# A three-pass graph block: f16 halves of the normalised rows stored by the first pass and loaded by the second, with two slots for the edges

## The chip, the cores and the metric

The kernel runs on one NeuronCore of a Trainium2 chip. It is written engine by engine: TensorE (PE, matrix products and transposes into PSUM), VectorE (DVE), ScalarE (ACT), GpSimd (POOL) and SyncE (SP, which here only starts transfers) each run a list of their own, and wait for one another through semaphores. The metric is the device time of one execution in microseconds.

## The reference

```python
xn = _layernorm(x, axis=-1)                                  # 10000 x 512, f32
x = x + gnn(xn, edges, W, b) + mix(xn[None], ...)[0]
x = x + ffn(_layernorm(x, axis=-1)[None], ...)[0]

# gnn: 2500 edges and one loop per row
h = xn @ W;  norm = deg_inv_sqrt[src] * deg_inv_sqrt[dst]
out = segment_sum(h[src] * norm[:, None], dst) + b
# mix: 8 heads of 64, 32 slices per head
x_mid = xn @ W_in + b_in;  q = softmax(x_mid @ Wq, over slices);  k = softmax(x_mid @ Wk, over rows)
out = (q @ (k.T @ (x_mid @ Wv))) @ W_out + b_out
# ffn: 8 experts of 32, each row uses its best two
```

The softmax of k runs over all 10,000 rows, so its maximum per column is known only when every row has been seen. That is why x is gone over more than once.

## The kernel before

Rows are worked on in 79 tiles of 128 (the last has 16), the 2500 edges in 20 tiles. After `prepare` (weights into f16 halves, degrees) come three passes over the rows, with `fold` (the small products that join the second pass's result to the third pass's weights) between the second and the third. Each pass is a block: all engines meet at its end. An f32 operand of a product is held as two f16 parts, its high half (the value rounded to f16) and its low half (what is left), and a product is the sum of three: high with high, low with high, high with low.

The order of the work in a pass is written out by hand. `over_tiles(engine, X, [(offset, body), ...])` (line 81) makes an engine's list: in step s it runs each body, in the order given, for tile s + offset. What is between the engines are waits for counters, so the order inside one engine is fixed, and an engine that waits holds back everything behind it. A tile with `t.base % 4 == 0` brings an edge tile along.

First pass (line 419), for each tile: SP loads x; VectorE makes mean and variance (L553, L560); POOL makes the reciprocal deviation (L502 to L506); VectorE normalises (L547); TensorE transposes the f32 rows, four blocks (L736); ScalarE copies the PSUM result as the high half (L691) and VectorE subtracts it for the low half (L565); TensorE makes h with 12 products (L726) and the logits of q and k with 12 more (L747). ScalarE scales h (L710) and VectorE adds its self loop into x (L668), both of which SP stores. Logits of k stay in SBUF as `k_logits`; q goes through a softmax over VectorE, ScalarE (L696) and POOL (L512), is transposed by TensorE (L759) and kept as halves (L701, L616). TensorE's order in one step is

```python
over_tiles(pe, X, [(0, h_product), (-3, q_transposes), (1, transposes), (0, qk_product)])
```

Second pass (line 768), for each tile: POOL has first reduced the column maximum over the partitions (L831); then POOL subtracts it from k (L865), ScalarE takes the exponent and the high half (L939, L946), VectorE the low half (L906). x is loaded from its input again, normalised by VectorE (L886), and split by ScalarE (L954) and VectorE (L896). TensorE sums k.T with x in six products, and k's columns in four of one column (L984, L988). For an edge tile POOL gathers 128 rows of h (L843), TensorE adds up those with one target (L1001), ScalarE scales them into a message (L963), and POOL adds the message into `y_table` (L856). There is one buffer each for the gathered rows, the PSUM sum and the message; a message waits for the scatter before it to land.

## Time and profile before

| what | value |
|---|---|
| median of 3 runs | 1181.92 us (1180.94 to 1183.99) |
| the profiled execution's own time | 1182.19 us |
| its span, first to last instruction | 1180.4 us |
| TensorE busy | 1029.1 us, 87% |
| VectorE busy | 980.6 us, 83% |
| GpSimd busy | 627.8 us, 53% |
| ScalarE busy | 580.8 us, 49% |
| DMA, mean over the span | 121 GB/s |

By the span's clock `prepare` runs to 41 us, the first pass to 521, the second to 726, `fold` to 753, the third pass to the end. A busy share is a mean over stages with different limits, so it is read stage by stage. Matmuls overlap in the pipeline: how long one takes is less telling than how far apart two start. Idle time of an engine is shown with the engine or transfer that ended it.

### The profile page before, as it was taken

Reading aid. Unit: us, or ns where it says so; the run is one execution under the profiler, and the core shown is the slowest. Engines: PE = TensorE matmul, PEld = TensorE weight load, DVE = VectorE, ACT = ScalarE, POOL = GpSimd, SP = SyncE. Lnnn points to the kernel's source line nnn. Section 1 sums busy time; section 2 is a strip of 40 time slices with the busy share of each in tenths; the row PEclk is TensorE's granted clock in tenths of the full one; section 3 lists DMA queues with packets and bytes.
Section 4 is the critical chain, followed back from the end, with each engine's and each line's share of the span. In section 5 each row is a group of like instructions: output and inputs, shape, how many; then the busy total and the mean of one; then the engine's idle time right before and its main releaser. Section 6 shows DMA issues by size and latency. Waiting matters only on the chain. (4 is left out here: it accounts for less than half of the span.)

```text
span 1180.4 us, 23824 instructions
## 1 busy us (share of the span) xinstructions
PE 1029.1 (87%) x5891; PEld 582.8 (49%) x5891; DVE 980.6 (83%) x2443; ACT 580.8 (49%) x1289; POOL 627.8 (53%) x1142
## 2 busy tenths in 40 slices
PE   3299999999999999955777776599999999999983
PEld 3155555555555555522333334266666666666651
DVE  4588888888888888856999995557998988999987
ACT  2233333333333333324666662377777777777762
POOL 4133333333333333325777773167788888788883
PEclk9599999999999999977999998899999999999998
DMA  3143443343333333323677667222333333333212
GB/s 82 40 137 138 145 136 142 137 138 136 136 136 138 137 142 137 120 93 105 179 185 189 175 174 203 57 64 79 106 108 107 106 109 99 107 107 108 73 55 90
DMA packets 94190, 143.22 MB, mean 121 GB/s; under 512 B 22362, under 2 KB 27529, under 8 KB 94129
## 3 DMA queue, kind: packets, MB, share of 16 engines
q1 hardware_dynamic: 83440, 132.01, 33.9%
q0 software_dynamic: 5120, 10.50, 4.5%
q10 hardware_dynamic: 5568, 0.02, 0.3%
q8 instruction: 23, 0.38, 0.1%
q14 instruction: 39, 0.31, 0.1%
HBM read 75.41 MB, written 66.99 MB: 121 GB/s over the span
## 5 line engine op out<-in xcount | busy, mean ns | idle before, releaser
L710 ACT ACTIVATE a_h<-ap_h,hcoef 128x512 f32<-128x512 f32 x79 | 54.3, 687 | 316.4 <-PE ap_h L726 316.4
L512 POOL TENSOR_TENSOR a_q<-a_q,a_total 128x256 f32<-128x256 f32 x79 | 48.8, 618 | 167.7 <-DVE a_total L612 167.1
L726 PE MATMUL ap_h<-w_hi,a_xT_hi 128*128 128x512 f16 x316 | 120.8, 382 | 1.4 <-DVE a_xT_lo L565 1.4
L1459 PE MATMUL cp_z<-k_logits 128*128 128x264 f16 x948 | 120.8, 278 | 0.0
L726 PE MATMUL ap_h<-w_hi,a_xT_lo 128*128 128x512 f16 x316 | 120.7, 382 | 0.0
L726 PE MATMUL ap_h<-w_lo,a_xT_hi 128*128 128x512 f16 x316 | 120.5, 381 | 0.0
L747 PE MATMUL ap_qk<-w_hi,a_xT_lo 128*128 128x512 f16 x316 | 119.8, 379 | 0.0
L747 PE MATMUL ap_qk<-w_hi,a_xT_hi 128*128 128x512 f16 x316 | 119.8, 379 | 0.0
L747 PE MATMUL ap_qk<-w_lo,a_xT_hi 128*128 128x512 f16 x316 | 119.8, 379 | 0.0
L1490 PE MATMUL cp_o<-k_logits 128*128 128x512 f16 x474 | 115.2, 379 | 0.0
L1438 PE MATMUL cp_a<-k_logits,qT_hi 128*128 128x512 f16 x316 | 107.6, 384 | 7.7 <-PEq L1103 7.7
L1732 POOL TENSOR_TENSOR k_logits<-k_logits 128x512 f32<-128x512 f32 x79 | 108.4, 1372 | 1.6 <-ACT c_x L1579 1.5
L668 DVE SCALAR_TENSOR_TENSOR a_x<-a_h,dinv,a_x 128x512 f32<-128x512 f32 x79 | 59.4, 752 | 59.2 <-ACT a_h L710 59.1
L1459 PEld LDWEIGHTS cp_z<-k_logits 128*128 128x128 f16 x948 | 93.3, 98 | 14.2
L984 PE MATMUL bp_g<-b_x_hi,b_k_hi 128*128 128x512 f16 (+1 forms) x158 | 60.0, 380 | 39.3 <-DVE b_k_lo L906 39.3
L502 POOL TENSOR_SCALAR a_var<-a_mv 128x1 f32<-128x1 f32 x79 | 15.5, 197 | 145.8 <-DVE a_mv L560 126.9
L865 POOL TENSOR_TENSOR b_k<-k_logits,b_kmax_all 128x256 f32<-128x256 f32 (+1 forms) x79 | 81.0, 1033 | 17.8 <-DVE b_k_lo L906 10.3
L896 DVE TENSOR_TENSOR b_x_lo<-b_xn,b_x_hi 128x512 f16<-128x512 f32 (+1 forms) x79 | 74.2, 939 | 15.1 <-ACT b_x_hi L954 11.9
L1557 DVE SCALAR_TENSOR_TENSOR c_x<-c_x,c_mean,k_logits 128x512 f32<-128x512 f32 x79 | 80.8, 1023 | 4.6 <-issue 2.8
L1505 DVE SCALAR_TENSOR_TENSOR k_logits<-cp_a,m_unscale,c_y 128x512 f32<-128x512 f32 x79 | 59.2, 749 | 15.1 <-PE cp_a L1438 7.0
L1490 PEld LDWEIGHTS cp_o<-k_logits 128*128 128x128 f16 x474 | 46.4, 98 | 47.4
L954 ACT ACTIVATE b_x_hi<-b_xn 128x512 f16<-128x512 f32 (+1 forms) x79 | 49.4, 626 | 38.2 <-DVE b_xn L886 38.0
(267 smaller groups left out, 2795.3 us busy)
## 6 DMA issues: line engine op xcount, KB each, us to landing
a_x<-in_x SPq DMA_DIRECT2D x78, 256.0 KB, 2.6
h_table<-a_h SPq DMA_DIRECT2D x78, 256.0 KB, 2.0
y_table<-a_x SPq DMA_DIRECT2D x78, 256.0 KB, 2.0
b_x<-in_x SPq DMA_DIRECT2D x78, 256.0 KB, 2.8
c_y<-y_table SPq DMA_DIRECT2D x78, 256.0 KB, 2.7
out_x<-k_logits SPq DMA_DIRECT2D x78, 256.0 KB, 2.0
k_logits<-in_L_mix_W_in SPq DMA_DIRECT2D x2, 1024.0 KB, 6.1
g<-in_dst SPq DMA_DIRECT2D x19, 64.0 KB, 2.9
```

Source lines behind the costliest of these rows:

```text
L668: nc.vector.scalar_tensor_tensor(xb[:, t.slot(X), :], hb[:, t.slot(R), :], keep.dinv[:, bass.ds(t.n, 1)], xb[:, t.slot(X), :], ALU.mult, A ...
L726: last = nc.tensor.matmul(ps_h[:, b, :], xs[:, b, k * P:(k + 1) * P], ws[:, k, D:2 * D], start=(k == 0 and n == 0), stop=(k == KD - 1 and ...
L747: last = nc.tensor.matmul(ps_qk[:, b, :], xs[:, b, k * P:(k + 1) * P], ws[:, k, 0:D], start=(k == 0 and n == 0), stop=(k == KD - 1 and n = ...
L865: nc.gpsimd.tensor_tensor(kb[0:r, t.slot(X), :], keep.k[0:r, t.n, :], kmax_all[0:r], ALU.subtract).then_inc(less_ok, 1)
L896: nc.vector.tensor_tensor(xs_lo[0:r, b, :], xn[0:r, t.slot(X), :], xs_hi[0:r, t.slot(X), :], ALU.subtract).then_inc(x_lo_ok, 1)
L984: last = nc.tensor.matmul(ps_g[:, c, :], ks[:, cols], xs, start=(t.j is None and t.base == 0 and n == 0), stop=(t.j is None and t.base == ...
L1438: last = nc.tensor.matmul(ps_a[:, b, :], qs[:, t.n, c * P:(c + 1) * P], ms[:, c, :], start=(c == 0 and n == 0), stop=(c == 1 and n == 2))
L1459: last = nc.tensor.matmul(ps_z[:, 0:ZC], xs[:, b, k * P:(k + 1) * P], ws[:, k, :], start=False, stop=(k == KD - 1 and n == 2))
L1490: last = nc.tensor.matmul(ps_o[:, b, :], hs[:, b, c * P:(c + 1) * P], ws[:, c, :], start=False, stop=(c == 1 and n == 2))
L1505: nc.vector.scalar_tensor_tensor(x1[:, q, :], ps_a[:, b, :], f.m_unscale[:], yb[:, t.slot(Y), :], ALU.mult, ALU.add, accum_out=sum1[:, q:q ...
L1557: nc.vector.scalar_tensor_tensor(x2[:, q, :], x2[:, q, :], mean2[:, q:q + 1], f.gain[:], ALU.subtract, ALU.mult).then_inc(sem["gained_ok"], 1)
L1732: nc.gpsimd.tensor_tensor(x1[:, q, :], x1[:, q, :], f.offset[:], ALU.add).then_inc(sem["offset_ok"], 1)
```

## The change

First pass. The normalised row tile `xn` is split before it is transposed: ScalarE makes the high half, VectorE the low half, both f16 in SBUF (`x16`). SP stores the pair to a new table in memory, `x16_table`, one transfer of 256 KB a tile. TensorE transposes the two f16 halves, eight blocks, into an f16 PSUM tile, and ScalarE copies all 1,024 columns to SBUF (`xT`). Mean and deviation are no longer kept for later, so POOL's copy of the mean goes. The f16 identity for the transposes is made in `prepare` instead of in `fold`.

```diff
+                def store_halves(t):
+                    r, b = t.rows(), t.slot(R)
+                    sp.wait_ge(x_lo_ok, t.n + 1)
+                    sp.dma_start(x16_table[bass.ds(t.n * P, r), :], x16[0:r, b].rearrange("p a n -> p (a n)")
+                                 ).then_inc(x16_out[b], 16)
+
...
-                over_tiles(sp, X, [(3, load), (1, load_targets), (0, store)])
+                over_tiles(sp, X, [(3, load), (1, load_targets), (1, store_halves), (0, store)])
```

```diff
                 def low_half(t):
-                    dve.wait_ge(xT_hi_ok, t.n + 1)
+                    dve.wait_ge(x_hi_ok, t.n + 1)
                     b = t.slot(R)
-                    nc.vector.tensor_tensor(xT_lo[:, b, :], ps_x[:, b, :], xT_hi[:, b, :], ALU.subtract
-                                            ).then_inc(xT_lo_ok, 1)
+                    nc.vector.tensor_tensor(x16[:, b, 1, :], xn[:], x16[:, b, 0, :], ALU.subtract
+                                            ).then_inc(x_lo_ok, 1)
...
-                over_tiles(dve, X, [(1, norm), (-2, totals), (0, find_earlier), (-1, bias_q), (-2, reciprocals),
-                                    (-1, bias_k), (0, distance_to_spare), (-1, row_max), (2, statistics),
-                                    (0, distance_if_before), (-1, less_max), (-1, column_max),
+                over_tiles(dve, X, [(1, norm), (-2, totals), (0, find_earlier), (-1, bias_q), (1, low_half),
+                                    (-2, reciprocals), (-1, bias_k), (0, distance_to_spare), (-1, row_max),
+                                    (2, statistics), (0, distance_if_before), (-1, less_max), (-1, column_max),
                                     (0, target_or_spare), (2, aggregate), (0, self_loop), (0, keep_target),
-                                    (1, low_half), (-3, low_q)])
+                                    (-3, low_q)])
```

```diff
                     b = t.slot(R)
+                    act.wait_ge(xn_ok, t.n + 1)
+                    if t.base >= R:
+                        act.wait_ge(xT_ps, t.n + 1 - R)
+                        act.wait_ge(x16_out[b], 16 * t.uses(R))
+                    nc.scalar.activation(x16[:, b, 0, :], xn[:], ACT.Copy).then_inc(x_hi_ok, 1)
+
+                def transposed(t):
+                    b = t.slot(R)
                     act.wait_ge(xT_ps, t.n + 1)
                     if t.base >= R:
                         act.wait_ge(qk_ps, t.n + 1 - R)
-                    nc.scalar.activation(xT_hi[:, b, :], ps_x[:, b, :], ACT.Copy).then_inc(xT_hi_ok, 1)
+                    nc.scalar.activation(xT[:, b], ps_x[:, b], ACT.Copy).then_inc(xT_ok, 1)
...
-                over_tiles(act, X, [(0, h_rows), (-3, high_q), (1, high_half), (-1, exponent)])
+                over_tiles(act, X, [(1, high_half), (-3, high_q), (0, h_rows), (1, transposed), (-1, exponent)])
```

```diff
                     b = t.slot(R)
-                    pe.wait_ge(xn_ok, t.n + 1)
+                    pe.wait_ge(x_lo_ok, t.n + 1)
                     if t.base >= R:
-                        pe.wait_ge(xT_lo_ok, t.n + 1 - R)
-                    for k in range(KD):
-                        last = nc.tensor.transpose(ps_x[:, b, k * P:(k + 1) * P], xn[:, b, k * P:(k + 1) * P],
-                                                   keep.ident[:])
+                        pe.wait_ge(xT_ok, t.n + 1 - R)
+                    for half in range(2):
+                        for k in range(KD):
+                            cols = slice(k * P, (k + 1) * P)
+                            last = nc.tensor.transpose(ps_x[:, b, half, cols], x16[:, b, half, cols], f.ident16[:])
                     last.then_inc(xT_ps, 1)
```

Second pass. The halves are loaded as they are, into eight slots; the normalisation and the split of x go. The subtraction of the maximum moves from POOL to VectorE. The reduction of the maximum over partitions, on POOL before, is done by TensorE and VectorE. Gathered rows, PSUM sums, messages and index columns have two slots each; a scatter waits for the landing of the one before it itself, and the message no longer does.

```diff
-        X, R = 4, 2
+        X, K, R = 8, 4, 2
...
                 def load(t):
                     if t.base >= X:
-                        sp.wait_ge(xn_ok, t.n + 1 - X)
-                    r = t.rows()
-                    sp.dma_start(xb[0:r, t.slot(X), :], x[bass.ds(t.n * P, r), :]).then_inc(x_in[t.slot(X)], 16)
+                        sp.wait_ge(g_ps, t.n + 1 - X)
+                    r, q = t.rows(), t.slot(X)
+                    sp.dma_start(xs[0:r, q].rearrange("p a n -> p (a n)"), x16_table[bass.ds(t.n * P, r), :]
+                                 ).then_inc(x_in[q], 16)
...
-                over_tiles(sp, X, [(2, load_targets), (5, load)])
+                        load_target_row(sp, etile(t), dst, dstrow, dstrow_in, t.base >= K, same_ok,
+                                        t.j is None and t.base // K == ETILES - 1)
+
+                over_tiles(sp, X, [(3, load_targets), (7, load)])
```

```diff
                 nc.gpsimd.memset(ones[:], 1.0).then_inc(ones_ok, 1)
-                nc.gpsimd.partition_all_reduce(kmax_all[:], keep.kmax[:], P, ROP.max).then_inc(kmax_ready, 1)
...
                 def scatter(t):
                     if not has_edges(t):
                         return
-                    j = etile(t)
+                    j, e = etile(t), eslot(t)
+                    if t.base >= R * K:
+                        pool.wait_ge(added, 16 * (j - 1))
+                    stand_alone(pool)
+                    nc.gpsimd.tensor_copy(dst_at[:, e:e + 1], keep.target[:, bass.ds(j, 1)]).then_inc(dst_at_ok, 1)
+                    pool.wait_ge(dst_at_ok, j + 1)
                     pool.wait_ge(msg_ok, j + 1)
-                    if t.base >= X:
+                    if t.base >= K:
                         pool.wait_ge(added, 16 * j)
-                    nc.gpsimd.tensor_copy(index[:, 1:2], keep.target[:, bass.ds(j, 1)]).then_inc(target_ok, 1)
-                    pool.wait_ge(target_ok, j + 1)
                     stand_alone(pool)
-                    pool.indirect_dma_start(y_table, bass.IndirectOffsetOnAxis(index[:, 1:2], 0), msg[:], None,
-                                            compute_op=ALU.add).then_inc(added, 16)
...
-                over_tiles(pool, X, [(2, gather), (3, less_max), (-4, scatter)])
+                    pool.indirect_dma_start(y_table, bass.IndirectOffsetOnAxis(dst_at[:, e:e + 1], 0), msg[:, e, :],
+                                            None, compute_op=ALU.add).then_inc(added, 16)
+
+                over_tiles(pool, X, [(3, gather), (-2, scatter)])
```

```diff
+                dve.wait_ge(kT_ps, 1)
+                nc.vector.tensor_reduce(kcol[:], ps_k[:, 0, 0:QC].rearrange("p (c n) -> p c n", c=2), AX.X, ALU.max
+                                        ).then_inc(kcol_ok, 1)
+                dve.wait_ge(kcol_ok, 1)
+                nc.vector.tensor_copy(kcolB[:], kcol[:].unsqueeze(2).to_broadcast([P, 2, P])).then_inc(kcolB_ok, 1)
+                dve.wait_ge(kmax_ps, 1)
+                nc.vector.tensor_copy(kmax_all[:], ps_k[:, 1, 0:QC]).then_inc(kmax_ready, 1)
+                dve.wait_ge(kmax_ready, 1)
+
+                def less_max(t):
+                    if t.base >= K:
...
-                                            ).then_inc(x_lo_ok, 1)
+                    nc.vector.tensor_tensor(kb[0:r, t.slot(K), :], keep.k[0:r, t.n, :], kmax_all[0:r], ALU.subtract
+                                            ).then_inc(less_ok, 1)
...
-                over_tiles(dve, X, [(0, low_x), (0, low_k), (2, norm), (1, same_target)])
+                over_tiles(dve, X, [(3, less_max), (1, low_k), (2, same_target)])
```

```diff
-                over_tiles(act, X, [(1, high_x), (1, high_k), (2, exponent), (-2, message)])
+                    if t.base >= R * K:
+                        act.wait_ge(added, 16 * (j - 1))
+                    nc.scalar.activation(msg[:, e, :], ps_e[:, e, :], ACT.Identity,
+                                         scale=keep.dst_dinv[:, bass.ds(j, 1)]).then_inc(msg_ok, 1)
+
+                over_tiles(act, X, [(2, exponent), (1, high_k), (-1, message)])
...
+                for c in range(2):
+                    last = nc.tensor.transpose(ps_k[:, 0, c * P:(c + 1) * P], keep.kmax[:, c * P:(c + 1) * P],
+                                               keep.ident[:])
+                last.then_inc(kT_ps, 1)
+                pe.wait_ge(kcolB_ok, 1)
+                for c in range(2):
+                    last = nc.tensor.matmul(ps_k[:, 1, c * P:(c + 1) * P], kcolB[:, c, :], keep.ident[:],
+                                            start=True, stop=True)
+                last.then_inc(kmax_ps, 1)
...
-                    pe.wait_ge(x_lo_ok, t.n + 1)
+                    q, r = t.slot(K), t.rows()
+                    pe.wait_ge(x_in[t.slot(X)], 16 * (t.uses(X) + 1))
```

```diff
-                    j = etile(t)
+                    j, e = etile(t), eslot(t)
                     pe.wait_ge(same_ok, j + 1)
-                    pe.wait_ge(hsrc_in, 16 * (j + 1))
-                    if t.base >= X:
-                        pe.wait_ge(msg_ok, j)
-                    nc.tensor.matmul(ps_e[:], same[:], hsrc[:], start=True, stop=True).then_inc(sum_ps, 1)
+                    pe.wait_ge(hsrc_in[e], 16 * (t.uses(R * K) + 1))
+                    if t.base >= R * K:
+                        pe.wait_ge(msg_ok, j - 1)
+                    nc.tensor.matmul(ps_e[:, e, :], same[:, e, :], hsrc[:, e, :], start=True, stop=True
+                                     ).then_inc(sum_ps, 1)
 
                 pe.wait_ge(ones_ok, 1)
-                over_tiles(pe, X, [(-1, products), (0, sum_edges)])
+                over_tiles(pe, X, [(0, products), (0, sum_edges)])
```

`fold` no longer makes the f16 identity and clears the first pass's semaphores as well as `prepare`'s (77 instead of 31). Some small buffers change their place.

What the lists look like, as the two programs have them. TensorE in the first pass, from the end of one `h_product` to the start of `qk_product` (ap_x is the PSUM tile of the transposes, ap_q that of q); before:

```order
L726 MATMUL ap_h<-w_lo,a_xT_hi 128x512
L759 MATMUL ap_q<-ident,a_q 128x128 [waits a_qT_lo_ok,a_q_ok]
L759 MATMUL ap_q<-ident,a_q 128x128
L736 MATMUL ap_x<-ident,a_xn 128x128 [waits a_xT_lo_ok,a_xn_ok]
L736 MATMUL ap_x<-ident,a_xn 128x128 x3
L747 MATMUL ap_qk<-w_hi,a_xT_hi 128x512 [waits a_k_ok,a_q_in_ok]
L747 MATMUL ap_qk<-w_hi,a_xT_lo 128x512
```

and now:

```order
L747 MATMUL ap_h<-w_lo,a_xT 128x512
L781 MATMUL ap_q<-ident,a_q 128x128 [waits a_qT_lo_ok,a_q_ok]
L781 MATMUL ap_q<-ident,a_q 128x128
L759 MATMUL ap_x<-ident,a_x 128x128 [waits a_xT_ok,a_x_lo_ok]
L759 MATMUL ap_x<-ident,a_x 128x128 x7
L769 MATMUL ap_qk<-w_hi,a_xT 128x512 [waits a_k_ok,a_q_in_ok]
L769 MATMUL ap_qk<-w_hi,a_xT 128x512
```

Four f32 transposes of `a_xn` that waited for the normalised rows became eight of the f16 pair (tile a_x, for x16), which wait for the low half; the place in the list is the same. The names a_xT stand for both halves now.

ScalarE in the first pass, one step in the part ahead of the loop; before:

```order
L701 ACTIVATE qT_hi<-ap_q 128x256 [waits a_q_ps]
L691 ACTIVATE a_xT_hi<-ap_x 128x512 [waits a_qk_ps,a_xT_ps]
L696 ACTIVATE a_q<-a_q,unscale 128x256 [waits a_less_ok]
L710 ACTIVATE a_h<-ap_h,hcoef 128x512 [waits a_y_ok,a_h_out1,a_h_ps]
L701 ACTIVATE qT_hi<-ap_q 128x256 [waits a_q_ps]
L691 ACTIVATE a_xT_hi<-ap_x 128x512 [waits a_qk_ps,a_xT_ps]
L696 ACTIVATE a_q<-a_q,unscale 128x256 [waits a_less_ok]
```

and now, two steps:

```order
L722 ACTIVATE qT_hi<-ap_q 128x256 [waits a_q_ps]
L731 ACTIVATE a_h<-ap_h,hcoef 128x512 [waits a_y_ok,a_h_out0,a_h_ps]
L712 ACTIVATE a_xT<-ap_x 128x1024 [waits a_qk_ps,a_xT_ps]
L717 ACTIVATE a_q<-a_q,unscale 128x256 [waits a_less_ok]
L705 ACTIVATE a_x<-a_xn 128x512 [waits a_x16_out0,a_xT_ps,a_xn_ok]
L722 ACTIVATE qT_hi<-ap_q 128x256 [waits a_q_ps]
L731 ACTIVATE a_h<-ap_h,hcoef 128x512 [waits a_y_ok,a_h_out1,a_h_ps]
L712 ACTIVATE a_xT<-ap_x 128x1024 [waits a_qk_ps,a_xT_ps]
L717 ACTIVATE a_q<-a_q,unscale 128x256 [waits a_less_ok]
```

The high half (L705) comes first in a step and reads SBUF; the copy of q's transposes (L722) now stands ahead of the rows of h (L731); the copy out of PSUM (L712) is 1,024 columns wide.

POOL at the start of the second pass (ISA with no operands is a change of its instruction set); before:

```order
L830 MEMSET b_ones 128x1
L831 ISA
L831 ISA b_kmax_all<-kmax 128x256
L865 ISA
L865 TENSOR_TENSOR b_k<-k_logits,b_kmax_all 128x256 [waits b_kmax_ready]
L840 COPY b_index<-src_t 128x1
L843 DMA b_hsrc<-h_table,b_index 128x512 [waits b_index_ok]
L865 TENSOR_TENSOR b_k<-k_logits,b_kmax_all 128x256 x3
L865 TENSOR_TENSOR b_k<-k_logits,b_kmax_all 128x256 [waits b_k_lo_ok]
L840 COPY b_index<-src_t 128x1 [waits b_sum_ps]
L843 DMA b_hsrc<-h_table,b_index 128x512 [waits b_index_ok]
L865 TENSOR_TENSOR b_k<-k_logits,b_kmax_all 128x256 [waits b_k_lo_ok] x3
```

and now:

```order
L856 MEMSET b_ones 128x1
L865 COPY b_src_at<-src_t 128x1
L868 DMA b_hsrc<-h_table,b_src_at 128x512 [waits b_src_at_ok]
L865 COPY b_src_at<-src_t 128x1
L868 DMA b_hsrc<-h_table,b_src_at 128x512 [waits b_src_at_ok]
L878 COPY b_dst_at<-target 128x1
L884 DMA y_table<-b_msg,b_dst_at 10128x512 [waits b_dst_at_ok,b_msg_ok]
L865 COPY b_src_at<-src_t 128x1 [waits b_sum_ps]
L868 DMA b_hsrc<-h_table,b_src_at 128x512 [waits b_src_at_ok]
L878 COPY b_dst_at<-target 128x1
L884 DMA y_table<-b_msg,b_dst_at 10128x512 [waits added,b_dst_at_ok,b_msg_ok]
```

The reduction and the two changes of the instruction set around it, and the subtractions, are gone; gathers run two edge tiles ahead of the scatters, and a scatter (L884) waits for `added`, the landing of the one before.

## Rows read from the trace of the kernel before

**Rows 1.** busy time by stage: us, each engine, clock, DMA share, GB/s
```profile
60.00:300.00 240.00, 240.00 (x1233) 124.58 (x1232) 210.40 (x602) 76.40 (x163) 79.56 (x193) 1.00 0.41 139
...
600.00:660.00 60.00, 45.82 (x285) 21.84 (x284) 60.00 (x89) 39.74 (x89) 45.90 (x54) 1.00 0.71 186
```

**Rows 2.** timeline, one tile of the first pass: start, us, engine, line, what
```profile
203.49 0.60 PE L736 MATMUL ap_x<-ident,a_xn 128*128 128x128 f32 x4
...
203.57 0.69 ACT L710 ACTIVATE a_h<-ap_h,hcoef 128x512 f32<-128x512 f32 x1 [3.83 <-PE ap_h L726]
...
203.93 0.38 PE L747 MATMUL ap_qk<-w_hi,a_xT_hi 128*128 128x512 f16 x1
...
206.52 0.38 PE L726 MATMUL ap_h<-w_hi,a_xT_hi 128*128 128x512 f16 x1
...
209.76 0.38 PE L747 MATMUL ap_qk<-w_hi,a_xT_hi 128*128 128x512 f16 x1
```

**Rows 3.** groups by line: busy us, mean ns, idle ahead and its releaser
```profile
L668 DVE SCALAR_TENSOR_TENSOR a_x<-a_h,dinv,a_x 128x512 f32<-128x512 f32 x79 | 59.4, 752 | 59.2 <-ACT a_h L710 59.1
...
L691 ACT ACTIVATE a_xT_hi<-ap_x 128x512 f16<-128x512 f32 x79 | 47.2, 598 | 13.6 <-PE ap_x L736 13.6
...
L701 ACT ACTIVATE qT_hi<-ap_q 128x256 f32 (+1 forms) x79 | 29.6, 375 | 3.6 <-PE ap_q L759 3.6
```

**Rows 4.** timeline of POOL in the second pass: two scatters
```profile
605.62 1.61 POOL L856 DMA_INDIRECT y_table<-b_msg,b_index  x1 [0.82 <-POOL b_index L853]
...
614.56 1.61 POOL L856 DMA_INDIRECT y_table<-b_msg,b_index  x1 [0.82 <-POOL b_index L853]
```

**Rows 5.** timeline of the second pass, all engines
```profile
600.15 0.16 PE L988 MATMUL bp_s<-b_ones,b_k_lo 128*128 128x1 f16 x1
...
600.18 0.38 PE L984 MATMUL bp_g<-b_x_hi,b_k_hi 128*128 128x512 f16 x1
...
601.31 2.04 POOL L865 TENSOR_TENSOR b_k<-k_logits,b_kmax_all 128x256 f32<-128x256 f32 x2
...
601.55 1.21 DVE L896 TENSOR_TENSOR b_x_lo<-b_xn,b_x_hi 128x512 f16<-128x512 f32 x1
601.57 0.38 PE L984 MATMUL bp_g<-b_x_hi,b_k_hi 128*128 128x512 f16 x1
...
605.17 1.10 PE L1001 MATMUL bp_e<-b_hsrc,b_same 128*128 128x512 f32 x2
...
606.11 0.38 PE L984 MATMUL bp_g<-b_x_hi,b_k_hi 128*128 128x512 f16 x1
```

**Rows 6.** timeline of the seam between first and second pass
```profile
521.11 0.10 POOL L830 MEMSET b_ones<- 128x1 f16 x1 [1.98 <-POOLq L467]
...
536.76 0.71 POOL L865 TENSOR_TENSOR b_k<-k_logits,b_kmax_all 128x256 f32<-128x256 f32 x1 [7.17 <-issue]
...
543.90 0.63 PE L984 MATMUL bp_g<-b_x_hi,b_k_hi 128*128 128x512 f16 x1
```

**Rows 7.** timeline of the seam between second pass and fold, POOL
```profile
719.20 1.58 POOL L856 DMA_INDIRECT y_table<-b_msg,b_index  x1 [0.80 <-POOL b_index L853]
...
726.03 0.14 POOL L1150 IOTA k_logits<- 128x8 int32 x1 [4.72 <-POOLq L809]
...
728.32 0.33 POOL L1154 TENSOR_SCALAR_AFFINE_SELECT ident<-ident 128x128 f16<-128x128 f16 x1
```

**Rows 8.** timeline of TensorE in the third pass, around an f16 transpose
```profile
905.39 0.22 PE L1470 MATMUL cp_c<-ident,k_logits 128*128 128x128 f16 x1
905.44 0.39 PE L1476 MATMUL cp_h<-ident,k_logits 128*128 128x128 f32 x2
```

**Rows 9.** instructions on b_x_lo: ns min/median/max, first and last start
```profile
L896 DVE TENSOR_TENSOR b_x_lo<-b_xn,b_x_hi x79: 671/691/1221, 538.6 to 715.0; 128x512 f16<-128x512 f32 x78, 16x512 f16<-16x512 f32 x1
```

**Rows 10.** the scatter into y_table, all 20 of the second pass
```profile
DMA to landing us min/median/max: 4.9/5.5/6.7
```

**Rows 11.** line 1161: the change of POOL's instruction set, starts in us
```profile
L1161 POOLq MODIFY_POOL_CONFIG  x2: 11/14/16, 729.2 to 729.3; - x2
```

More of the change, by code:

```diff
@@ L237, in _ @@
                 own.do(nc.gpsimd.memset(keep.mhalf[:], -0.5))
+                own.do(nc.gpsimd.memset(f.ident16[:], 0.0))
                 own.settle()
@@ L245, in _ @@
                                         ).then_inc(earlier_ok, 1)
+                own.do(nc.gpsimd.affine_select(out=f.ident16[:], in_=f.ident16[:], compare_op=ALU.not_equal,
+                                               fill=1.0, base=0, pattern=[[-1, P]], channel_multiplier=1))
                 nc.gpsimd.iota(iota_i[:], [[1, P]], base=0, channel_multiplier=0).then_inc(iota_ok, 1)
@@ L494, in _ @@
                     sp.wait_ge(h_out[q], 16 * len(range(q, TILES, R)))
+                    sp.wait_ge(x16_out[q], 16 * len(range(q, TILES, R)))
             @block.gpsimd
@@ L724, in h_product @@
                     for k in range(KD):
-                        for n, (xs, ws) in enumerate(parts):
-                            last = nc.tensor.matmul(ps_h[:, b, :], xs[:, b, k * P:(k + 1) * P], ws[:, k, D:2 * D],
+                        for n, (half, ws) in enumerate(parts):
+                            last = nc.tensor.matmul(ps_h[:, b, :], xT[:, b, half, k * P:(k + 1) * P], ws[:, k, D:2 * D],
                                                     start=(k == 0 and n == 0), stop=(k == KD - 1 and n == 2))
@@ L745, in qk_product @@
                     for k in range(KD):
-                        for n, (xs, ws) in enumerate(parts):
-                            last = nc.tensor.matmul(ps_qk[:, b, :], xs[:, b, k * P:(k + 1) * P], ws[:, k, 0:D],
+                        for n, (half, ws) in enumerate(parts):
+                            last = nc.tensor.matmul(ps_qk[:, b, :], xT[:, b, half, k * P:(k + 1) * P], ws[:, k, 0:D],
                                                     start=(k == 0 and n == 0), stop=(k == KD - 1 and n == 2))
```

198 lines of the change are left out of this document (80 added, 118 removed).

## The prediction, as put on record before the changed kernel ran

> **What bounds the kernel now.** I read the table of busy time by stage first, then the timeline of one tile in each pass, then the waits at the seams. In the first pass TensorE is busy 240.00 of 240 us at the full granted clock of 1.00 (2.4 GHz) [rows 1]; one tile begins 5.83 us after the one before (203.93 to 209.76) with no gap between its matmuls [rows 2]. VectorE is next: over the pass's 79 tiles it waits 59.2 us for the rows of h, 0.75 us a tile [rows 3]. The reader is to see that only what lengthens TensorE's own list there, or stops it, counts.
>
> In the second pass VectorE is busy 60.00 of 60 us, TensorE 45.82, and the DMA engines 0.71 [rows 1]. Four tiles, with one scatter of edges among them, take 8.94 us (605.62 to 614.56) [rows 4]. TensorE needs less: a tile's ten matmuls take 1.39 us (600.18 to 601.57), the sum of one edge tile 0.94 us (605.17 to 606.11) [rows 5], so 4 x 1.39 + 0.94 = 6.5 us.
>
> Between the passes stands a seam: POOL's first instruction is at 521.11, its first subtraction of the maximum at 536.76, the first product at 543.90 [rows 6]. The fold begins at 726.03, after the last scatter, begun at 719.20 [rows 7].
>
> **The first pass.** On TensorE four f32 transposes of x take 0.44 us (203.49 to 203.93) [rows 2]; eight f16 ones stand in their place. The f16 form occurs in the third pass, 0.05 us from its start to the next matmul's [rows 8]; eight make 0.40 to 0.44 us. I take a difference of nothing. Bounds: 3 us less over 79 tiles, and, if each cost what an f32 one costs (0.11 us), 8 x 0.11 - 0.44 = 0.44 us a tile, 35 us more. The nearest row is the f16 one. The weight loads should lie under them: a load with a one-column matmul passes in 0.03 us (600.15 to 600.18) [rows 5].
>
> The Trainium skill ("TensorE: Matmul & The Clock Gate", Back-to-back issue gap) gives about 81 ns for a matmul of 128 columns in a stream of weight loads and matmuls; by that eight would take 0.65 us and the total be some 17 us higher. Rows 8 show 50 ns, but for one transpose alone and not for eight in a row; so it is the first rival.
>
> Is the new copy in time for the next h_product? A tile's order on ScalarE becomes high half, q copy, h rows, transposed copy, exponent. The PSUM copy of 256 elements takes 0.375 us, that of 512 takes 0.598 [rows 3], so 256 elements cost 0.22 us and 1,024 cost 0.598 + 2 x 0.22 = 1.04 us, an estimate. The h rows (0.69 us) began at 203.57 [rows 2]; now the q copy runs first, from about 203.75 to 204.1, then the h rows to 204.8, the transposed copy to 205.8. The next h_product begins at 206.52 [rows 2]: 0.7 us to spare. The low half moves up to VectorE's fifth place in a tile and reads SBUF; on SBUF the same operation takes 0.67 us at its shortest [rows 9], as it does from PSUM, and it ends most of an iteration before its transposes. So the period stays 5.83 us. The extra store, 256 KB a tile behind SP's load of x, raises the DMA share of 0.41 [rows 1] by a third, an estimate; loads are issued three tiles ahead. What changes is the first tile: its halves are made before its transposes instead of after, at about the same price, and the copy of 1.04 us comes on top, with hand-overs: +1.5 us, an estimate.
>
> If the low half meets POOL it is dearer: such a subtraction took 1.21 us (601.55) beside one of POOL's (601.31) [rows 5]. That is 0.54 us more, less than the 0.75 us that VectorE waits; so nothing, and without that wait 0.54 x 79 = 43 us. The Trainium skill ("SBUF — State Buffer", SBUF: two separate sides) says that a VectorE operation with two SBUF inputs and a GpSimd operation that reads SBUF shut each other out for a whole instruction; the trace agrees in rows 5, and the third rival is what it does if more of them meet.
>
> **The seam.** POOL's all-reduce goes, and with it the two changes of its instruction set around it. In its place stand two transposes, a maximum, a copy, two small products and a copy on TensorE and VectorE, then a subtraction, two exponents, and the high and the low half of k. I take nine of these at 0.4 to 0.5 us and two on a cold TensorE at 0.8, which with hand-overs is 5.7 us, an estimate from rows of such sizes [rows 3]. The pass starts 1.5 us later, at 522.6, and its first product is at 528.3, not 543.90.
>
> **The second pass.** VectorE loses the normalisation and the low half of x and gains the subtraction on 256 elements: some 1.0 us a tile, an estimate, against TensorE's 6.5 / 4 = 1.6. ScalarE loses the high half of x. What is late next is one of two paths.
>
> TensorE's own: 79 x 1.39 + 20 x 0.94 = 128.6 us, and 2 us for a first stretch at the lower clock: last product done at 658.9. The last edge sum is two tiles earlier (656.1); message and issue take 1.6 us (657.7), the landing 5.5 at the median [rows 10], and the fold begins 1.3 us after it, as before (719.20 + 5.5 = 724.7 against 726.03 [rows 7]): fold at 664.5, 61.5 us earlier.
>
> The scatters': each waits until the one before has landed. A scatter lands 4.9 to 6.7 us after its start, median 5.5 [rows 10], and POOL needs some 0.65 us to start one (it idles 0.82 after the copy of its index [rows 4], of which I give 0.17 to the copy's own hand-over). First scatter at 528.3 + 2.8 (a tile at the lower clock) + 1.9 (a sum at the lower clock) + 1.6 = 534.6; then 19 periods of landing + 0.65, the last landing, and 1.3. At a landing of 5.5 the period is 6.15, below 6.5, and TensorE bounds. But the same bytes must now move in less time: 0.71 x 8.94 = 6.35 us of the DMA engines for four tiles [rows 1, 4], a share of 0.94 at a period of 6.75. So I take a landing of 6.1, midway between 5.5 and 6.7: 534.6 + 19 x 6.75 + 6.1 + 1.3 = 670.3, 55.8 us earlier. The ends are 61.5 (TensorE) and, at 6.7, 534.6 + 19 x 7.35 + 6.7 + 1.3 = 682.3, 43.8 us. On POOL the gather for two edge tiles on is queued behind the waiting scatter, and TensorE's sum waits for that gather: so a slow scatter stops TensorE after some groups.
>
> **The fold and after.** POOL clears 77 semaphores instead of 31, but no longer makes an identity there. The 31 lie between the end of that identity (728.32 + 0.33) and the change of instruction set at 729.2 [rows 7, 11], 0.55 us, so 46 more cost at most 0.8 us, and the identity that goes (0.33 and its clearing) gives about as much back. I take nothing, between -0.8 and +0.8. The third pass keeps its list.
>
> **Sum.** The profiled execution took 1182.19 us (span 1180.4), the median run 1181.92: as good as the same. 1182.2 - 55.8 = 1126.4; I say 1126.
>
> **The rivals.**
> - Dearer transposes. If a weight load (0.03) does not hide under its transpose (0.054, a quarter of the 2.59 / 12 = 0.216 us of a 512-column matmul from 203.93 to 206.52 [rows 2]), eight take 0.67 us: 0.23 x 79 = 18 us, 1144; at the f32 price 1161. For it: eight in a row are nowhere in the trace. Against: the one in rows 8 has its own load and still takes 0.05.
> - The DMA engines bound. Their 6.35 us leave little room for queueing; if landings grow past the largest seen, to 7.35 us, the period is 8: 534.6 + 152 + 7.35 + 1.3 = 695.3, 30.8 us earlier, 1151. For it: the share is 0.71 in the mean already. Against: loads are issued seven tiles ahead and can wait; the scatter needs only its turn.
> - VectorE becomes the bound of the first pass: slower. An operation with two SBUF inputs that meets POOL costs 0.54 us. From 0.75 us a tile TensorE waits; from 0.75 + 55.8 / 79 = 1.46 the whole change is slower. Three meetings a tile cost 1.62: (1.62 - 0.75) x 79 = 69, 1195. For it: the low half reads SBUF now. Against: POOL has one long operation a tile, and the low half is queued ahead of what releases it.
> - The change doesn't do what it says: edges stay in single file at 8.94 us, because a scatter still waits for the one before; only the seam is gained, 15.6 us: 1167.
>
> **How the numbers follow.** Forecast, the period between 6.5 and 7.35: 0.68, 1120 to 1138. Dearer transposes 0.12, DMA 0.13, single file 0.02, slower 0.05. The range 1114 to 1146 holds the forecast, below it 3 us of cheaper transposes and a little of the fold and the start, above it the first rival's 1144. A change of 0.3% (3.5 us) is about what can be told from none. Faster 0.94, same 0.01, slower 0.05.
>
> **What would show it.** After the change: the first pass still at 5.83 us a tile, TensorE without gaps, a tile's transposes some 0.43 us; the second pass's first product about 6 us after POOL's first instruction there; scatters 6.5 to 7.35 us apart, and TensorE waiting for gathered rows only if they are over 6.5. I am wrong if the first pass is over 5 us longer, if scatters are 8 us apart, or if the fold takes longer than before.

## The result, and the profile after

The changed kernel takes 1136.59 us (median of 4 runs, 1134.83 to 1137.46) against 1182.16 us: a ratio of 0.9611, 95% interval [0.9594, 0.9628]. The forecast was 1126, between 1114 and 1146. The profiled execution took 1137.46 us, the longest of the four; its span is 1135.6. The stages below are those of the two profiled executions.

| stage | before, us | after, us | forecast, us |
|---|---|---|---|
| POOL's first instruction of the second pass, from the span's start | 521.11 | 521.95 | 522.6 |
| from there to the first product | 22.79 | 10.20 | 5.7 |
| from the first product to the first scatter | 7.98 | 5.52 | 6.3 |
| first to last scatter, 19 periods | 167.32 (8.81 each) | 136.24 (7.17 each) | 128.25 (6.75 each) |
| last scatter to the fold | 6.83 | 7.53 | 7.4 |
| fold, first POOL instruction to that of the third pass | 27.25 | 29.58 | 27.25 |
| third pass, to the span's end | 427.1 | 424.6 | 427.1 |

The two stages of [rows 1], by the same view (us of the stretch, then busy us of TensorE, its weight loads, VectorE, ScalarE, POOL; clock, DMA share, GB/s):

```profile
60.00:300.00 240.00, 240.00 (x1396) 124.71 (x1394) 213.59 (x600) 120.00 (x204) 77.78 (x153) 1.00 0.55 183
...
560.00:640.00 80.00, 76.25 (x484) 36.28 (x483) 37.09 (x105) 41.25 (x103) 34.87 (x46) 1.00 0.88 235
```

In the first pass TensorE is still gapless. In the second it rose from 45.82 of 60 us to 76.25 of 80, VectorE fell from 60.00 of 60 to 37.09 of 80, and the DMA share is 0.88 where it was 0.71.

A tile of the first pass on TensorE, which answers to [rows 2]:

```profile
203.80 0.61 PE L759 MATMUL ap_x<-ident,a_x 128*128 128x128 f16 x8
204.24 0.59 PE L769 MATMUL ap_qk<-w_hi,a_xT 128*128 128x512 f16 x2
...
209.64 0.61 PE L759 MATMUL ap_x<-ident,a_x 128*128 128x128 f16 x8
```

Eight f16 transposes pass in 0.44 us (203.80 to 204.24), as four f32 ones did, and a tile still takes 5.84 us. ScalarE's wide copy and VectorE's wait for the rows of h, over the whole pass:

```profile
L712 ACT ACTIVATE a_xT<-ap_x 128x1024 f16<-128x1024 f16 x79 | 80.8, 1022 | 1.9 <-PE ap_x L759 1.9
...
L681 DVE SCALAR_TENSOR_TENSOR a_x<-a_h,dinv,a_x 128x512 f32<-128x512 f32 x79 | 59.3, 751 | 44.1 <-ACT a_h L731 43.8
```

The seam, which answers to [rows 6]: timeline of the changed kernel.

```profile
521.95 1.78 SPq L841 DMA_DIRECT2D b_x<-x_table  x4
521.95 0.10 POOL L856 MEMSET b_ones<- 128x1 f16 x1 [1.98 <-POOLq L473]
...
523.77 0.43 SPq L171 DMA_DIRECT2D b_dstrow<-in_dst  x1
...
525.21 0.76 DVE L911 TENSOR_TENSOR b_k<-k_logits,b_kmax_all 128x256 f32<-128x256 f32 x2
...
526.54 0.40 ACT L959 ACTIVATE b_k_hi<-b_k 128x256 f16<-128x256 f32 x1
531.05 0.29 DVE L930 TENSOR_SCALAR b_same<-b_dstrow,dst_f 128x128 f32<-128x128 int32 x1 [5.08 <-DMA b_dstrow<-in_dst]
...
531.59 0.42 DVE L920 TENSOR_TENSOR b_k_lo<-b_k,b_k_hi 128x256 f16<-128x256 f32 x1
...
532.15 1.01 PE L999 MATMUL bp_g<-b_x,b_k_hi 128*128 128x512 f16 x2 [7.44 <-DVE b_k_lo L920]
```

k is ready for its low half at 526.94. But on VectorE that subtraction (L920) is queued behind the comparison of the first edge tile (L930), and this waits 5.08 us for a row of targets, whose load SP issued behind four loads of x (256 KB each). That wait is in no step of the prediction.

Scatters, which answer to [rows 4, 10]: the view of the scatter's line in the changed kernel.

```profile
L884 POOL DMA_INDIRECT y_table<-b_msg,b_dst_at x20: 1585/1608/1849, 537.7 to 673.9; - x20
its engine sat idle before it (us, times) until:
  DMA y_table<-b_msg,b_dst_at: 59.5, 18
...
DMA to landing us min/median/max: 5.0/6.3/7.5
```

In 18 of 20 cases POOL waits for the landing of the scatter before. The median landing went from 5.5 to 6.3 us. And who else waited in the pass, behind the seam (the table of waits from 535 to 675 us: waiter, awaited, us in total, times, longest):

```profile
POOL y_table L884 <- DMA y_table<-b_msg,b_dst_at: 59.5, 18, 4.3
...
DVE b_same L930 <- DMA b_dstrow<-in_dst: 15.1, 12, 2.2
...
PEld bp_g L999 <- DVE b_k_lo L920: 6.1, 14, 1.0
...
PE bp_e L1016 <- DMA b_hsrc<-h_table,b_src_at: 1.8, 3, 0.7
```

The second line is the wait of the seam again: VectorE waits for the row 12 more times. TensorE's waits for the low half of k, which stands behind that comparison in VectorE's list, go when the rows come early (the run *rows ahead* below has none in 560 to 640 us).

### The profile page after: what moved, and what is told of

It reads as the page before. It is cut to its first block and busy times, and to the rows that moved or that the text cites. A ratio compares the mean times of both kernels' runs of the same rounds, so it can differ in the third digit from the quotient of the medians.

```text
span 1135.6 us, 23910 instructions
## 1 busy us (share of the span) xinstructions
PE 1028.7 (91%) x6213; PEld 582.3 (51%) x6213; DVE 876.1 (77%) x2367; ACT 620.7 (55%) x1289; POOL 552.8 (49%) x983
## 5 line engine op out<-in xcount | busy, mean ns | idle before, releaser
L747 PE MATMUL ap_h<-w_hi,a_xT 128*128 128x512 f16 x632 | 189.3, 381 | 1.1 <-ACT a_xT L712 1.1
L769 PE MATMUL ap_qk<-w_hi,a_xT 128*128 128x512 f16 x632 | 188.0, 379 | 0.0
L722 ACT ACTIVATE qT_hi<-ap_q 128x256 f32 (+1 forms) x79 | 30.3, 383 | 185.7 <-PE ap_q L781 185.7
L747 PE MATMUL ap_h<-w_lo,a_xT 128*128 128x512 f16 x316 | 120.4, 381 | 0.0
L769 PE MATMUL ap_qk<-w_lo,a_xT 128*128 128x512 f16 x316 | 119.8, 379 | 0.0
L999 PE MATMUL bp_g<-b_x,b_k_hi 128*128 128x512 f16 (+1 forms) x316 | 95.9, 385 | 11.3 <-DVE b_k_lo L920 11.3
L747 PEld LDWEIGHTS ap_h<-w_hi,a_xT 128*128 128x128 f16 x632 | 62.0, 98 | 76.5 <-ACT a_xT L712 1.4
L681 DVE SCALAR_TENSOR_TENSOR a_x<-a_h,dinv,a_x 128x512 f32<-128x512 f32 x79 | 59.3, 751 | 44.1 <-ACT a_h L731 43.8
L769 PEld LDWEIGHTS ap_qk<-w_hi,a_xT 128*128 128x128 f16 x632 | 58.5, 98 | 56.0
L712 ACT ACTIVATE a_xT<-ap_x 128x1024 f16<-128x1024 f16 x79 | 80.8, 1022 | 1.9 <-PE ap_x L759 1.9
L705 ACT ACTIVATE a_x<-a_xn 128x512 f16<-128x512 f32 x79 | 49.7, 630 | 54.2 <-DVE a_xn L560 54.2
L920 DVE TENSOR_TENSOR b_k_lo<-b_k,b_k_hi 128x256 f16<-128x256 f32 (+1 forms) x79 | 33.4, 424 | 57.3 <-ACT b_k_hi L959 57.0
```

The costliest lines, as they stand in the source:

```text
L681: nc.vector.scalar_tensor_tensor(xb[:, t.slot(X), :], hb[:, t.slot(R), :], keep.dinv[:, bass.ds(t.n, 1)], xb[:, t.slot(X), :], ALU.mult, A ...
L705: nc.scalar.activation(x16[:, b, 0, :], xn[:], ACT.Copy).then_inc(x_hi_ok, 1)
L712: nc.scalar.activation(xT[:, b], ps_x[:, b], ACT.Copy).then_inc(xT_ok, 1)
L747: last = nc.tensor.matmul(ps_h[:, b, :], xT[:, b, half, k * P:(k + 1) * P], ws[:, k, D:2 * D], start=(k == 0 and n == 0), stop=(k == KD - ...
L769: last = nc.tensor.matmul(ps_qk[:, b, :], xT[:, b, half, k * P:(k + 1) * P], ws[:, k, 0:D], start=(k == 0 and n == 0), stop=(k == KD - 1 a ...
L999: last = nc.tensor.matmul(ps_g[:, c, :], ks[:, cols], part, start=(t.j is None and t.base == 0 and n == 0), stop=(t.j is None and t.base = ...
```

## The experiments

Two theories at the start. *Chain*: scatters in single file set the pace, and the loads beside them lengthen each landing. *Bytes*: the DMA engines have no more to give. The pass is measured from POOL's first instruction to that of the fold, 159.49 us in the changed kernel. Executions of one and the same first pass end between 521.95 and 524.49 us, so a total is less sharp than a pass.

**Two tables.** Scatters no longer wait for each other.

```diff
-                    if t.base >= K:
-                        pool.wait_ge(added, 16 * j)
-                    pool.indirect_dma_start(y_table, ..., msg[:, e, :], None, compute_op=ALU.add).then_inc(added, 16)
+                    pool.indirect_dma_start((y_table, f.y_odd)[e], ..., msg[:, e, :], None, compute_op=ALU.add
+                                            ).then_inc(added[e], 16)
```

> The changed kernel, but messages of odd edge tiles are added into a second table (filled like y_table by one more 256 KB store a tile in the first pass, and never read), so their sums are missing from the output; a scatter waits for the landing of the one two before it. Theory (chain): scatters in single file set the pace of the second pass, 7.17 us from start to start in the changed kernel (landing of 6.3 and some 0.7 to the next start). Then the mean period falls to TensorE's list of 6.5 to 6.6 us, the fold begins some 12 us earlier after the pass's start, total about 1125. Rival (bytes): the DMA engines, busy 0.87 to 0.90 there, have no more to give; two scatters at a time land later, at 8 us and over, the period stays at 7.0 to 7.2, total 1135 to 1138. Rival (TensorE): its list with its stalls is the bound, period 7.1, total 1136. The first pass stays at 5.64 us a tile by all.

Measured: 1137.61 us; the first pass ended at 526.21, the second took 155.46 us, period 6.91. What ended POOL's wait before a scatter (us, times), and TensorE's only wait in 560 to 640 us:

```profile
  ACT b_msg L969: 61.5, 19
  DMA y_odd<-b_msg,b_dst_at: 2.3, 1
```
```profile
PE bp_g L1000 <- DVE b_k_lo L921: 4.1, 6, 1.1
```

POOL waited for a landing only once. So the scatters were free, and yet the period did not fall to 6.5: something else held it. TensorE waited for the low half of k alone.

**Half the bytes.**

```diff
+                    if t.base >= X:
+                        sp.dma_start(xs[0:r, q, 0, :], x16_table[bass.ds(t.n * P, r), 0:D]).then_inc(x_in[q], 16)
```

> The changed kernel, but from the ninth tile on the second pass loads only the high halves (128 KB instead of 256 KB a tile); the products take the low halves of the first eight tiles, so the sums of k.T with x are off. Theory (chain): landings grow from 5.5 to 6.3 us because of the loads beside them; with half the bytes they fall to 5.0 to 5.4, the chain's period would be 5.7 to 6.1, TensorE bounds at 6.5 to 6.6, total 1124. Rival (bytes): the same 6.5, with a DMA share of 0.6. Rival (a landing has nothing to do with the loads): period 7.17, total 1136. With the run on two tables: if that one stays at 7.1 and this one falls, it is the bytes; if both fall, the chain under load.

Measured: 1132.06 us, the pass 152.19 us. The line of the scatter:

```profile
DMA to landing us min/median/max: 5.0/5.2/8.0
```

Half the loads bring the landing down from 6.3 to 5.2 us. 12 of the first 18 gaps between scatters are 6.48 to 6.62 us: TensorE's list shows. The mean stays at 6.77, since a few are 7.1 and the last, beside the first loads for the fold, is 8.92; the total is 8 us above the theory's 1124. The landing does hang on the loads.

**Less work for TensorE.**

```diff
-                        for n, (ks, part) in enumerate(((khi, hi), (khi, lo), (klo, hi))):
+                        for n, (ks, part) in enumerate(((khi, hi), (khi, lo))):
```

> The changed kernel without the product of low k with high x: two of the ten matmuls of a tile in the second pass are left out, 2 x 0.216 x 4 = 1.7 us less on TensorE per four tiles, 4.8 instead of 6.5. Theory (chain), and the rival of bytes: nothing changes, period 7.0 to 7.2, total 1135 to 1138. Rival (TensorE bounds at 6.5 and its stalls): period 5.5 to 6.2, total 1105 to 1118.

Measured: 1136.50 us, period 7.03.

```profile
560.00:640.00 80.00, 62.81 (x388) 28.92 (x389) 37.33 (x107) 41.37 (x104) 37.33 (x47) 0.94 0.87 237
```

TensorE, busy 62.81 of 80 us instead of 76.25, even at a granted clock of 0.94 instead of 1.00, does not set the pace.

**The first row first.**

```diff
-                    if has_edges(t):
+                    if has_edges(t) and not (t.j is None and t.base == 0):
...
+                load_target_row(sp, 0, dst, dstrow, dstrow_in, False, same_ok, False)
                 over_tiles(sp, X, [(3, load_targets), (7, load)])
```

> The changed kernel with the load of the first edge tile's targets put ahead of the first loads of x in the second pass. Theory (a wait behind a wait): VectorE's low half of k for tile 0 is queued behind a comparison that waits for that row, 5.08 us; with the row there early the first product begins about 5.7 us after the pass's first instruction on POOL instead of 10.2, the first scatter some 3.8 us earlier, and as the scatters' chain sets the end, all of it reaches the end: total about 1133. Rival: the first products wait for the halves of x anyway or the chain catches up, gain under 1 us: 1136.

Measured: 1133.56 us, 3.0 less. The first product:

```profile
528.14 1.01 PE L1000 MATMUL bp_g<-b_x,b_k_hi 128*128 128x512 f16 x2 [2.83 <-DVE b_k_lo L921]
```

It comes 5.60 us after POOL's first instruction (522.54), 4.6 less than in the changed kernel; the first scatter starts at 534.03, the period is 7.11. The pass takes 154.46 us instead of 159.49, so the chain carries all of it to the fold.

**Rows in two slots, ahead.** After these four a second chain was the suspect: the row has one slot, so the next load waits for the comparison, then stands behind loads of x in SP's list, and VectorE's list waits for it.

```diff
-        dstrow = m.sb("b_dstrow", [P, P], I32)
+        dstrow = m.sb("b_dstrow", [P, R, P], I32)
...
-                over_tiles(sp, X, [(3, load_targets), (7, load)])
+                over_tiles(sp, X, [(7, load_targets), (7, load)])
```

> The changed kernel with two slots for the row of targets, loaded seven tiles ahead (four tiles earlier than now), each in front of the loads of x that it stood behind. Theory (two chains, each enough to hold the period near 7): the waits of VectorE for the row, 15.1 us in the pass, go, and with them most of TensorE's waits for the low half of k; the seam gives back some 4.5 us as with the first row early; but scatters still wait for each other, period 7.0 to 7.15: total 1131 to 1134. Rival (the row was the one cause, the scatters only follow): period 6.6, total 1122 to 1126.

**Two tables, and rows ahead**: both edits.

> The run on two tables (odd edge tiles' sums missing from the output, one more store a tile in the first pass) with the rows of targets in two slots and ahead as well. Theory (two chains): with both waits gone TensorE's list is left, period 6.5 to 6.65, the pass from POOL's first instruction to the fold's some 148 us where the changed kernel takes 159.5; total 1127 to 1131, since the first pass of the run on two tables ended 4 us later. Rival (the DMA engines have no more to give): period 6.9 to 7.2, total 1133 to 1138.

Measured: rows ahead alone 1133.04 us, period 7.01, and no wait for a row left; landings and the waits for them as they were:

```profile
  DMA y_table<-b_msg,b_dst_at: 57.3, 18
```

Both together 1128.94 us, though the pass began at 529.11; it took 143.66 us, period 6.52. Busy time there, by stage, as above, and two scatters:

```profile
560.00:640.00 80.00, 80.00 (x517) 37.98 (x516) 38.78 (x113) 44.61 (x113) 44.38 (x50) 1.00 0.93 253
```
```profile
612.42 1.84 POOL L890 DMA_INDIRECT y_odd<-b_msg,b_dst_at  x1 [2.11 <-ACT b_msg L974]
619.04 1.83 POOL L890 DMA_INDIRECT y_table<-b_msg,b_dst_at  x1 [2.21 <-ACT b_msg L974]
```

TensorE has no gap left, at 253 GB/s. That fells *bytes*, and shows two chains, either of which keeps the period near 7: without the scatters' 6.91, without the rows' 7.01, without both 6.52. In the changed kernel POOL waits for a landing 18 times out of 20, so there the scatters' is the one that binds.

**Clearings late.**

```diff
-                for handle in used_sems:
-                    nc.gpsimd.sem_clear(handle)
...
                 nc.gpsimd.partition_all_reduce(peak_all[:, 1:5], peak[:, 1:5], P, ROP.max
                                                ).then_inc(sem["peak_all_ok"], 1)
+                for handle in used_sems:
+                    nc.gpsimd.sem_clear(handle)
```

> The changed kernel with the 77 clearings of semaphores in the fold put behind the first reduction over partitions on POOL. Theory: each clearing holds POOL's sequencer about 0.06 us (46 more moved the change of the instruction set from 3.2 to 6.1 us after the fold's first instruction), and the reduction waits for that change, not for the peaks, so the fold shrinks from 29.6 to about 26.8 us: total about 1134. Rival: the weights' loads, which come later too, hold the peaks, and the fold stays over 29 us: 1136.6.

Measured: 1135.15 us, the fold 27.77 instead of 29.58. The line of the reduction, first in the changed kernel, whose fold begins at 681.44, then here, from 680.26:

```profile
L1172 POOLq MODIFY_POOL_CONFIG  x2: 11/14/16, 687.5 to 687.6; - x2
L1172 POOL PARTITION_ALL_REDUCE k_logits<-k_logits x1: 387/387/387, 693.5 to 693.5; - x1
```
```profile
L1169 POOLq MODIFY_POOL_CONFIG  x2: 6/8/11, 682.6 to 682.7; - x2
L1169 POOL PARTITION_ALL_REDUCE k_logits<-k_logits x1: 385/385/385, 690.5 to 690.5; - x1
```

The change of the instruction set starts 2.3 us into the fold instead of 6.1, but takes 7.8 us instead of 5.9, so 1.8 of 3.7 us are kept. The peaks were ready at 689.28, 1.2 us before the reduction. Neither theory had that, and the fold stays above the 26.8 us expected.

**Edges in single file again.**

```diff
-        X, K, R = 8, 4, 2
+        X, K, R = 8, 4, 1
...
-                        act.wait_ge(added, 16 * (j - 1))
+                        act.wait_ge(added, 16 * j)
```

> The changed kernel with one slot each for gathered rows, sums, messages and index columns, and the message waiting for the scatter before, as in the kernel before; all else of the change stays. Theory (chain of scatters): to a landing of 5.5 to 6.3 us come the message (0.7), its hand-overs and the index copy with its 0.8, period 7.9 to 8.5, total 1152 to 1163. Rival (VectorE's 8.94 of the kernel before came from this chain): period 8.94, total 1170. Rival (the slots earn nothing): 7.17, 1137.

Measured: 1167.61 us (1160.96 to 1172.98); in the profiled execution, the longest, the period is 8.78. The waits of the pass:

```profile
ACT b_msg L968 <- DMA y_table<-b_msg,b_dst_at: 61.8, 11, 6.7
POOL b_src_at L865 <- PE bp_e L1016: 54.2, 18, 5.6
```

The period lies between the two prices, 8.5 and 8.94. ScalarE's exponents stand behind the waiting message, and so TensorE stops too; my sum had left that out. VectorE is busy 28.47 of 80 us here, so these 8.78 us are not its own. The second slots, with the wait moved to the scatter, are worth some 31 us, of a gain of 46.

**The reduction back on POOL.**

```diff
+                nc.gpsimd.partition_all_reduce(kmax_all[:], keep.kmax[:], P, ROP.max).then_inc(kmax_ready, 1)
...
-                nc.vector.tensor_copy(kmax_all[:], ps_k[:, 1, 0:QC]).then_inc(kmax_ready, 1)
...
```

> The changed kernel with the maximum over partitions reduced on POOL again (two changes of its instruction set), TensorE and VectorE no longer doing it. Theory: the first product comes about 22.8 us after POOL's first instruction, as in the kernel before, instead of 10.2, and the gathers and scatters, queued behind the reduction, as much later: about 12 us, total 1148 to 1150. Rival (the chain of scatters and the loads, already in flight, make up for some of it): 1140 to 1144.

Measured: 1146.01 us, 9.4 more, but elsewhere than expected. The first product comes 11.0 us after POOL's first instruction (522.55 to 533.58), only 0.8 later than without. The line of the fold's first POOL instruction:

```profile
L1151 POOLq MODIFY_POOL_CONFIG  x2: 11/11/11, 679.3 to 679.3; - x2
L1151 POOL IOTA k_logits<- x1: 133/133/133, 690.9 to 690.9; 128x8 int32 x1
```

With no subtraction left on POOL, nothing in the pass needs the second change of the instruction set (copies, memsets and scatters go on without it). It waits for the fold's iota, where it takes 11.6 us beside the weights' loads: the fold, from that change's start (679.3) to the third pass, takes 37.2 us instead of 29.6.

**The two mends together**, and with them the second expert weights loaded ahead of the 1 MB weights:

```diff
+    sp.dma_start(f.w2[:], W2.rearrange("e j n -> (e j) n").rearrange("(c p) n -> p c n", p=P)
+                 ).then_inc(sem["w2_in"], 16)
     sp.dma_start(f.win[:], W_in.rearrange("(k p) n -> p k n", p=P)).then_inc(sem["win_in"], 16)
```

> The changed kernel with two slots for the rows of targets, loaded ahead, and with the fold's clearings behind its first reduction, both as run before by themselves (3.6 and 1.4 us under the changed kernel's median). Theory (the two gains lie one behind the other and add up): total 1131 to 1132, the fold about 27.8 us. Rival (one hides the other): 1133.

> The run before, and the second expert weights (512 KB) loaded ahead of the two 1 MB weights instead of behind them. Theory: with the clearings out of the way the fold's first reduction waits for the peaks, and these for that load (VectorE waited 1.64 us for it); peaks up to 1.6 us earlier, the fold about 26.5 us, total about 1130.5. Rival: the reduction waits for the change of POOL's instruction set by now, under 0.5 us: 1131.5.

Measured: 1130.42 us, ratio to the kernel before 0.9547 [0.9529, 0.9565]; and 1129.28 us, 0.9542 [0.9528, 0.9555]. All their executions lie below those of the changed kernel (1134.83 to 1137.46); the two are not told apart. The gains add up. With the weights moved the peaks are ready 7.3 us into the fold instead of 9.2, yet its first reduction starts 11.5 us into it instead of 10.3: the change of the instruction set, begun at the same place, took 9.0 instead of 7.8 us, and the fold 28.96 instead of 27.76. So the reduction waits for that change, as the rival said; neither total, 1130.5 or 1131.5, was met, and the 1.1 us between the two medians is not the fold's.

## Why the prediction was right, and where it was not

- **First pass, nothing per tile: held.** Eight transposes 0.44 us, a tile 5.84, VectorE's wait for the rows of h down from 0.75 to 0.55 us (43.8 over 79 tiles), so the new order had its cover. ScalarE's copy of 1,024 columns takes 1.02 us against 1.04. The Trainium skill ("TensorE: Matmul & The Clock Gate", Back-to-back issue gap) would have made the eight 0.65 us, an estimate from its 81 ns; the measurement decides: 0.055 us for each, with its own weight load. Dearer transposes, the first rival, fell there; VectorE as the bound fell too: its low half took 0.68 to 0.69 us on every one of the 79 tiles, never the 1.21 of a meeting with POOL.
- **The seam, first product 5.7 us into the pass: missed, 10.2.** The nine small steps were sized well: with the row loaded first they take 5.60 us. What failed is the list of waits: another wait took the place of the one removed. The prediction asked what is queued behind the scatter on POOL, and did not ask the same of the comparison on VectorE. In the kernel before the row had landed by 526.44, long before the first low half of k (behind the subtraction at 536.76 [rows 6]), so its wait cost nothing there.
- **Why the seam shrank: wrong part of the change.** I gave it to the reduction's two changes of the instruction set. The run with the reduction back shows that at the seam of the changed kernel they cost 0.8 us: the second change was made for the subtraction (529.5 to 536.76 before), which POOL no longer does, and the first lies beside the wait for the row. With the row loaded first it would lie there uncovered, 11.0 against 5.6 us, so some 5.4 us, an estimate from two runs; the two edits were not run together. The reduction's going is worth 9.4 us as the kernel stands, mostly in the fold.
- **The second pass, scatters bound at a period of 6.75: mechanism held, size missed, 7.17.** 19 x 0.42 = 8.0 us, the largest error. Both terms of the period were too small. Read scatter by scatter, the first 19 landings take 6.33 us in the mean, and 6.1 was taken; the next scatter starts 0.84 us behind the landing, never under 0.80, and 0.65 was taken. The 0.17 given off to the copy's hand-over had no row behind it: the 0.82 of [rows 4] is there whole. 6.33 + 0.84 = 7.17, so the row with its single slot has next to no part in that sum; it is the next chain below (6.91 with the scatters free). With two slots, all loads and scatters in file the period is 6.96 to 7.17 with the row in one slot (five runs) and 6.97 to 7.01 with rows ahead (three runs), so what the row adds there is not told from the spread; what early rows gain is the seam. The price of TensorE's own path, 6.5, is what both cut chains leave (6.52).
- **DMA as the bound: fell.** With both chains cut TensorE ran gapless at a DMA share of 0.93. **Single file:** the price of that rival, 1167, is near what one slot took, 1167.61. That they agree so closely is luck, as the executions of that run span 12 us and its period is 8.78, not 8.94; but the slots do what the change says.
- **The fold, +0.8 us at most: missed, +2.3.** I took the 31 clearings to lie between the end of the identity and the change of the instruction set (0.55 us). But POOL's sequencer runs ahead of POOL's long memsets, so most of them lay beside these. The clearings, before and after:

```profile
L1158 POOLq EVENT_SEMAPHORE_RANGE_CLEAR  x31: 44/44/48, 726.8 to 728.9; - x31
```
```profile
L1169 POOLq EVENT_SEMAPHORE_RANGE_CLEAR  x77: 44/44/48, 681.4 to 686.8; - x77
```

  They start 0.071 us apart, so 46 more are 3.3 us, and the fold's one memset now ends at 683.63, with over half of them still to come. From the fold's first instruction the change of the instruction set is 3.17 us off before (726.03 to 729.2 [rows 7, 11]) and 6.06 now (681.44 to 687.5), 2.9 more; the reduction waited for it, not for the peaks. 0.6 of that came back, as the change itself took 5.9 us instead of 6.5. My own test, a fold no longer than before, failed.
- **The third pass** is 2.5 us shorter in the profile of after, and nothing in it was changed. The step from the 49th to the 50th tile's products took 6.83 us in the profile before and 4.99 in the one after; the chain of waits of before has there

```profile
999.07 2.64 issue
```

  and after has no such piece; most of the rest is in the last five tiles. The eleven other runs, whose third pass is the same as the changed kernel's, take 423.9 to 426.4 us there, so most of the 2.5 us is no more than executions differ by; what holds them there was not tried.

Sum of the misses: 3.1 (first scatter, 537.67 against 534.6) + 8.0 + 0.1 + 2.3 - 2.5 = 11.0, from 1126.4 to 1137.4; the profiled execution took 1137.46. That the total lies inside the range is in part luck: its upper end was put there for dearer transposes, which cost nothing, and not for the row's wait or the clearings, and the third pass gave 2.5 us back for no reason of the change.

## What to carry to other kernels

When a wait goes, walk each engine's list to the next instruction that waits for a transfer, and ask in which queue that transfer stands and behind how many bytes: a 64 KB row behind four 256 KB loads held up the first product by 4.6 us here. Where two chains have nearly the same length, cutting one shows little; cut both before you call either harmless, or the engine that runs them saturated. An instruction that an engine no longer runs may also take a change of state with it, and that change then shows up at the next instruction that needs it.

## What the runs showed of the hardware

- A change of POOL's instruction set is no fixed price. From its start to the first instruction behind it, with the DMA share of that stretch: 5.6 us in `prepare` (0.00), 5.9 in the changed kernel's fold (687.6 to 693.51; 0.32), 6.5 in that of before (729.3 to 735.78; 0.60), 7.1 and 7.2 at the seam before (0.75, then 0.00), 7.2 there with the reduction back (0.81), and 7.8, 7.8, 9.0 and 11.6 in folds where it began sooner after the weights' loads were issued (0.65, 0.60, 0.60, 0.69). The Trainium skill ("GPSIMD Engine Reference", Instruction dispatch) puts the load of the code at the first call behind it at about 6 us, which the shortest of these bear out. The longest all stand beside loads, but 7.2 at a share of 0.00, and 6.5 and 9.0 at the same 0.60, show that the loads alone do not set it; no run measured what does.
- Clearing a semaphore takes 0.071 us of POOL's sequencer (77 starts in 5.4 us, 31 in 2.1), hidden only as long as POOL has something longer to do.
- A scatter with addition of 256 KB lands in 5.2 us at the median beside half the loads and in 6.3 beside all; the next one in single file starts 0.80 us or more behind the landing.
